# Two more tiles of a layer's pair products in three rounded terms, and squares as the remainder, in a three-layer interaction kernel

## The chip, the cores and the metric

One core of one Trainium2 chip. The metric is the device time of one execution in microseconds. All times below are microseconds unless marked ns.

## What is computed

The input x has 1024 examples, 39 fields and 16 values for each field. Three layers follow, each a sum over pairs of a field of the input and a row of the layer before, with weights and a bias; the outputs of the second and third, summed over the 16 values, are returned.

```python
x0 = x
xk = x
for idx, s in enumerate([128, 128, 128]):
    w = weights[idx].reshape(39, fk, s)      # fk = 39, then 128, 128
    out = jnp.einsum('bid,bjd,ijs->bsd', x0, xk, w) + biases[idx][None, :, None]
    outs.append(out)
    xk = out
return jnp.sum(jnp.concatenate(outs[1:], axis=1), axis=-1)
```

## The kernel before, in words

The 16384 columns (example and value) are taken in 32 chunks of 512, each of four blocks of 128 columns.

**Layer one.** x_i x_j is symmetric, so 780 products are enough. They are laid out by the host in six tiles of 128 products (T0 to T5, `NT`) and a rest of 12 (`REST`). For a tile VectorE multiplies two arrays that SP has loaded (`xs`, `xa`) into one of three buffers `z` (`make_pairs`, L564), and TensorE multiplies it with its weights and adds up in `o0_p` (`layer0`). Four of the tiles do this as one f32 product (L690). The two in `FINE`, T2 and T5, do it in three rounded terms: ScalarE rounds the tile to fp32r (`high_pairs`, L430, `zfh`), VectorE subtracts to get what the rounding left (`low_pairs`, L581, `zfl`), and TensorE does high times high, high times the low part of the weights, and low times high (L682 to L684). The rest is multiplied by VectorE from `xb` to `zb` (L552) three times over, on three ranges of partitions, rounded by ScalarE (L423), its remainder taken by POOL (L345), and one product of TensorE (L675) does all three terms. ScalarE and VectorE then split the sum into a high and a low half, `o0h` (L416) and `o0l` (L571).

**Layer two.** For each block, TensorE makes ten groups q = 0 to 9 of up to four fields, each by three rounded products (L718, L719, L720) into one of six PSUM banks (`RING`). The groups 1, 3, 6, 8 (`ACT_GROUPS`) are scaled by ScalarE into `tm` (L450) and added up by POOL (L369, L381, then L386, L392, L394); the others are scaled and accumulated by VectorE, one instruction of 128x128 for each field (L599, `mac_group`). A TensorE matmul into a bank waits until the group six before has been taken from it.

**Layer three.** A small product by block (`g_sum`, L732 to L734) collects over the values into `gs`; after 40, 80 and 120 blocks 39 f32 products make a batch of outputs (L747), spread over slots 14 to 21 of chunks 10, 20 and 30. The last 8 blocks are the tail: 39 f32 products of 64 columns (L774) when all else is done, then one step of VectorE (L662) and the store.

**The order.** The order of each engine is written out by hand. A chunk has 40 slots, one for each group (slot = 10 x block + q), and each engine runs through the slots of a chunk in the same order. Tables say in front of which slot an engine does another thing, for the layer-one tiles of the chunk after: `DVE_PAIRS` (VectorE makes a tile: the rest at slot 0, then T0 to T5 at 5, 7, 10, 15, 17, 20), `ACT_FINE` and `DVE_FINE` (rounding and subtraction), `PE_PAIRS` (TensorE's product, T0 to T5 at 13, 15, 19, 23, 25, 29, the rest at 30), `ACT_O0` and `DVE_O0` (33 and 35). Chunk 0, which is made in three stages, has tables of its own (`DVE_FIRST`, `PE_FIRST`). Engines wait for each other through semaphores that count up; SP's queue of loads is in order as well, and a load waits there until its buffer has been read. At the start w1 comes in ten parts, each rounded by ScalarE (`high_weights`, L410) and its low part taken by VectorE or POOL (`low_weights`, L242).

Of the kernel before, what the change touches and what calls it, by code (L numbers as in the profile page):

```python
# [77 lines left out]
DVE_WEIGHTS = {2: 6, 5: 8}  # L78
ACT_SUM = 5
# [77 lines left out]
def cin_kernel(nc: bass.Bass, xp, xq, xr, xt, w0, b0, w1, b1, w2, b2, out, tail):  # L157
# [4 lines left out]
    with ctx:  # L162
# [85 lines left out]
        def _(sp):  # L248
            def load_pairs(st):

                c, a, e = STAGES[st]
                cols = slice(c * CH + a, c * CH + e)
                if c == 0:
                    k = 0 if st else 1
                    if st == 0:
# [4 lines left out]
                    for k in range(2):  # L260
                        sp.dma_start(xb0[:, k, a // S:e // S, :],
                                     xr[0:REST, k, cols].rearrange("p (k s) -> p k s", s=S)).then_inc(first_in[st], 16)
# [71 lines left out]
        def _(pool):  # L334
            pool.memset(xe[:, :, 0, :, F:FX].bitcast(f32), 1.0).then_inc(xd_set, 1)
            pool.memset(xe[:, :, 1, :, F:FX].bitcast(f32), 0.0).then_inc(xd_set, 1)
            pool.memset(xd[:, :, :, :, :, :].bitcast(f32), 0.0).then_inc(xd_set, 1)
            for q in range(1, NW, 2):
                low_weights(pool, q)

            def low_rest(c, sums):
# [55 lines left out]
        def _(act):  # L397
# [20 lines left out]
            def high_rest(c):  # L418

                st = LEAD + c  # L420
                act.wait_ge(z_ready, made(st, NT))
                act.wait_ge(z_used, used(st - 1, NT))
                act.activation(zr[:, :], zb[:, :], ACT.Copy).then_inc(zh_ready, 1)  # L423

            def high_pairs(st, t):

                act.wait_ge(z_ready, made(st, t))
                if fined(st, t) > 1:
                    act.wait_ge(z_used, used(*last_fine(st, t)))
                act.activation(zfh[:, :], z[:, (st * NT + t) % ZR, :], ACT.Copy).then_inc(zfh_ready, 1)  # L430

# [100 lines left out]
        def _(dve):
            def make_pairs(st, t):
# [5 lines left out]
                if c == 0 and t == (0 if st else 2):  # L539
                    dve.wait_ge(first_in[st], 64)  # L540
                if t == NT:
                    p = RK if c else REST
                    if c:
                        dve.wait_ge(xb_in, 16 * c)
                    if c == 1:
                        dve.wait_ge(z_used, used(LEAD, NT))
                    elif c:
                        dve.wait_ge(zr_ready, c - 1)
                    to, of = zb[0:p, a:e], [xb[0:p, k, a:e] for k in range(2)]
                    if c == 0:  # L550
                        to, of = to.rearrange("p (k s) -> p k s", s=S), [xb0[:, k, a // S:e // S, :] for k in range(2)]
                    dve.tensor_tensor(to, of[0], of[1], ALU.mult).then_inc(z_ready, 1)  # L552
                    return
# [108 lines left out]
            dve.scalar_tensor_tensor(out=y2t[:, :], in0=b2row[:, :], scalar=float(D), in1=y2_p[0:TAIL, 0:S],  # L662
                                     op0=ALU.mult, op1=ALU.add).then_inc(tail_ready, 1)

        @block.tensor
        def _(pe):
            def layer0(st, t):
# [160 lines left out]
```

## Time and profile before

| | us |
|---|---|
| median of three runs | 1205.28 (1204.66 to 1206.19) |
| the profiled execution | 1203.93 |
| its span, first to last instruction | 1202.1 |
| TensorE busy | 1177.0 |
| VectorE busy | 1053.0 |
| POOL busy | 944.5 |
| ScalarE busy | 783.4 |

The profile comes from one execution, whose own time is 1.35 below the median of the runs. Busy time of TensorE is that of matmuls, which overlap one another; so the price of one is read from the distance between starts and not from its length. A row names the line, the engine, the operation, out<-in, and shapes as partitions x elements. DVE is VectorE, ACT ScalarE, PE TensorE, PEld its weight loads, SPq SP's queue.

### The profile page before, as it was taken

How to read it: one execution, taken by the hardware profiler on the slowest of the kernel's cores; microseconds unless marked ns; L12 is line 12 of the kernel's file. 1: busy time of each engine (PE TensorE's matmuls, PEld its weight loads, DVE VectorE, ACT ScalarE, POOL GpSimd, SP SyncE). 2: the span in 40 equal slices, each digit the busy share in tenths (PEclk: the TensorE clock that was granted, in tenths of full speed). 3: DMA queues.
4: the chain of work that ended last, by engine and by line, in shares of the span. 5: the costliest groups of instructions: out<-in, count | busy, mean ns of one | idle time of the engine just before them, and what ended most of it. 6: DMA issues, size and time to landing. Idle time of an engine off the chain costs nothing.

```text
span 1202.1 us, 20288 instructions
## 1 busy us (share of the span) xinstructions
PE 1177.0 (98%) x5041; PEld 922.7 (77%) x5041; DVE 1053.0 (88%) x3169; ACT 783.4 (65%) x2601; POOL 944.5 (79%) x967
## 2 busy tenths in 40 slices
PE   5999999999999999999999999999999999999997
PEld 4677878777777778777777777787777777777787
DVE  5899999999998399999999998399999999999284
ACT  4477777767676277777676776277676677777173
POOL 5588888888887288888888888288888898888274
PEclk9999999999999999999999999999999999999999
DMA  7532252333322222222233221222222332221000
GB/s 209 174 107 70 79 174 73 90 92 98 98 87 54 62 72 87 83 78 88 91 97 97 93 72 49 87 64 79 89 79 90 95 98 95 70 73 60 12 6 3
DMA packets 97825, 101.50 MB, mean 84 GB/s; under 512 B 42980, under 2 KB 56900, under 8 KB 97580
## 3 DMA queue, kind: packets, MB, share of 16 engines
q1 hardware_dynamic: 96556, 99.15, 27.3%
q10 hardware_dynamic: 1152, 1.06, 0.3%
q8 instruction: 40, 0.66, 0.2%
q14 instruction: 77, 0.63, 0.2%
HBM read 93.88 MB, written 1.05 MB: 79 GB/s over the span
## 4 chain that ended last, share of the span: by engine, by line
PE 93%; DVE 5%; issue 1%; DMA 1%; ACT 1%; SPq 0%; DVEq 0%; ACTq 0%
PE p L718 23%; PE p L720 23%; PE p L719 23%; PE o_p L690 9%; PE p L747 5%; DVE acc L599 3%; PE g_p L732 1%; PE g_p L733 1%; PE g_p L734 1%; DVE z L564 1%; PE o_p L682 1%; PE o_p L684 1%; PE o_p L683 1%; PE p L774 1%; DMA gs<-w 1%
## 5 line engine op out<-in xcount | busy, mean ns | idle before, releaser
L599 DVE SCALAR_TENSOR_TENSOR acc<-p,xn,acc 128x128 f32<-128x128 f32 x2564 | 701.7, 338 | 91.8 <-PE p L720 89.2
L450 ACT ACTIVATE tm<-p,xn 128x128 f32<-128x128 f32 x2044 | 581.9, 368 | 206.8 <-PE p L720 205.8
L718 PE MATMUL p<-w1h,o0h 128*128 128x512 f32 (+1 forms) x1280 | 558.5, 436 | 6.9 <-DVE o0l L571 2.0
L720 PE MATMUL p<-w1h,o0l 128*128 128x512 f32 (+1 forms) x1280 | 499.3, 390 | 0.0
L719 PE MATMUL p<-w1l,o0h 128*128 128x512 f32 (+1 forms) x1280 | 498.8, 390 | 0.0
L381 POOL TENSOR_TENSOR su<-su,tm 128x512 f32<-128x512 f32 x255 | 352.6, 1383 | 86.7 <-issue 32.7
L718 PEld LDWEIGHTS p<-w1h,o0h 128*128 128x128 f32 x1280 | 241.6, 189 | 86.8 <-DVE acc L599 36.0
L719 PEld LDWEIGHTS p<-w1l,o0h 128*128 128x128 f32 x1280 | 241.8, 189 | 69.4 <-issue 29.9
L720 PEld LDWEIGHTS p<-w1h,o0l 128*128 128x128 f32 x1280 | 241.3, 189 | 51.5
L369 POOL TENSOR_TENSOR su<-tm 128x512 f32<-128x512 f32 x128 | 173.8, 1358 | 86.7 <-ACT tm L450 81.8
L564 DVE TENSOR_TENSOR z<-xs,xa 128x512 f32<-128x512 f32 (+2 forms) x204 | 209.1, 1029 | 0.6 <-DMA gs<-xr 0.4
L690 PE MATMUL o_p<-z,w0s 128*128 128x512 f32 (+2 forms) x288 | 139.3, 571 | 10.0 <-DVE z L564 9.9
L386 POOL TENSOR_TENSOR hs<-su 128x256 f32<-128x256 f32 x128 | 123.6, 966 | 10.0
L392 POOL TENSOR_TENSOR hs<-hs,acc 128x256 f32<-128x256 f32 x127 | 94.7, 746 | 15.0 <-DVE acc L599 5.4
L430 ACT ACTIVATE zfh<-z 128x512 fp32r<-128x512 f32 x60 | 37.9, 632 | 98.9 <-DVE z L564 98.9
L438 ACT ACTIVATE t<-p,xn 128x128 f32<-128x128 f32 x128 | 47.0, 368 | 77.6 <-PE p L720 74.8
L355 POOL TENSOR_TENSOR o1l<-o1t,o1h 128x128 fp32r<-128x128 f32 x127 | 74.6, 587 | 16.8
L690 PEld LDWEIGHTS o_p<-z,w0s 128*128 128x128 f32 x288 | 54.7, 198 | 24.3 <-DVE w0s L605 8.3
L747 PE MATMUL p<-gs,w2s 128*128 128x320 f32 x234 | 67.2, 434 | 2.3 <-ACT gs L475 2.3
L599 DVE SCALAR_TENSOR_TENSOR acc<-p,xn,b1row 128x128 f32<-128x128 f32 x128 | 43.7, 342 | 27.8 <-ACT t L438 26.9
L394 POOL TENSOR_TENSOR o1t<-hs 128x128 f32<-128x128 f32 x127 | 58.4, 460 | 10.0
L747 PEld LDWEIGHTS p<-gs,w2s 128*128 128x128 f32 x234 | 44.2, 190 | 19.9 <-ACT gs L475 3.6
(53 smaller groups left out, 727.9 us busy)
## 6 DMA issues: line engine op xcount, KB each, us to landing
xs<-xp SPq DMA_DIRECT2D x187, 256.0 KB, 3.5
xa<-xq SPq DMA_DIRECT2D x93, 256.0 KB, 2.7
xb<-xr SPq DMA_DIRECT2D x31, 304.0 KB
xd<-xe SPq DMA_DIRECT2D x256, 20.0 KB, 2.0
w2s<-w SPq DMA_DIRECT2D x1, 2496.0 KB, 9.3
xn<-xt SPq DMA_DIRECT2D x31, 78.0 KB, 1.8
gs<-w SPq DMA_DIRECT2D x9, 256.0 KB, 7.1
xs<-xp SPq DMA_DIRECT2D x1, 768.0 KB
```

The costliest lines, as they stand in the source:

```text
L369: pool.tensor_tensor(su[:, :], tm[:, 0, :], tm[:, 1, :], ALU.add).then_inc(pool_done, 1)
L381: pool.tensor_tensor(su[:, :], su[:, :], tm[:, k, :], ALU.add).then_inc(pool_done, 1)
L386: pool.tensor_tensor(hs[:, :, :].rearrange("p a s -> p (a s)"), su[:, 0:2 * S], su[:, 2 * S:4 * S], ALU.add).then_inc(pool_done, 1)
L392: pool.tensor_tensor(hs[:, :, :], hs[:, :, :], acc[:, b % 2, :, :], ALU.add).then_inc(pool_done, 1)
L450: mul = act.activation(tm[:, k, S * j:S * j + S], p_p[BANK[g]][:, S * j:S * j + S], ACT.Copy, scale=xn[:, b // BPC % 2, b % BPC, i:i + 1])
L564: dve.tensor_tensor(z[:, v % ZR, 0:e - a], xs[:, t, a:e], xa[:, t // 2, a:e], ALU.mult)\
L599: dve.scalar_tensor_tensor(out=dst, in0=src, scalar=xn[:, b // BPC % 2, b % BPC, i:i + 1], in1=dst if n >= 2 else t0[:, :] if n else b1row ...
L690: pe.matmul(o0_p[:, a:e], at, rows, start=(t == 0), stop=(t == NT)).then_inc(z_used, 1)
L718: pe.matmul(dst, high, wh, start=True, stop=False)
L719: pe.matmul(dst, high, wl, start=False, stop=False)
L720: pe.matmul(dst, low, wh, start=False, stop=True).then_inc(p_ready, 1)
L747: mm = pe.matmul(y2_p[:, 0:n], w2s[:, i, :], gs[:, i, 0:n], start=(i == 0), stop=(i == F - 1))
```

## The change

T1 and T4 are done in three rounded terms as well, so that `FINE` is four of the six tiles, with two buffers for `zfh` and `zfl` in place of one. The pairs are laid out anew, so that the rest holds twelve squares; ScalarE makes them from `xb` by its Square function (rounded for all partitions, and unrounded in place for the range that POOL needs), and VectorE has no instruction for the rest after chunk 0. VectorE makes T0 one chunk earlier, in front of slot 37. All places in the tables move. The tail's products go to two column tiles in turn, even ones to the upper 64 PSUM partitions and odd ones to the lower; ScalarE copies the odd sum out of PSUM and VectorE adds it. Of w1, POOL takes part 8 in place of 9 and VectorE 9 in place of 8, and ScalarE rounds some parts a slot earlier. SP loads the rest's rows once and not in two halves, and the load for a later chunk waits for POOL's use of `xb` (`zr_ready`).

```diff
-DVE_PAIRS = {slot: (n - 1) % NZ for n, slot in enumerate((0, 5, 7, 10, 15, 17, 20))}
-PE_PAIRS = {slot + 8: t for slot, t in DVE_PAIRS.items() if t < NT}
-PE_PAIRS.update({19: 2, 29: 5, 30: NT})
-del PE_PAIRS[18], PE_PAIRS[28]
+DVE_AHEAD = (39, 37)
+DVE_PAIRS = {2: 1, 5: 2, 10: 3, 15: 4, 20: 5}
+PE_PAIRS = {4: 0, 12: 1, 16: 2, 20: 3, 25: 4, 29: 5, 30: NT}
...
-DVE_FIRST.update({24 + n: ((3, (n - 1) % NZ),) for n in range(NZ)})
+DVE_FIRST.update({25 + t: ((3, t),) for t in range(NT)})
...
-FINE = (2, 5)
-ACT_FINE = {12: 2, 22: 5}
-DVE_FINE = {14: 2, 24: 5}
+FINE = (1, 2, 4, 5)
+ACT_FINE = {6: 1, 9: 2, 18: 4, 23: 5}
+DVE_FINE = {9: 1, 12: 2, 22: 4, 25: 5}
...
-ACT_WEIGHTS = {0: (3,), 1: (4, 5), 2: (6,), 3: (7,), 4: (8, 9)}
-DVE_WEIGHTS = {2: 6, 5: 8}
+ACT_WEIGHTS = {0: (3,), 1: (4, 5, 6), 2: (7,), 3: (8, 9)}
+DVE_WEIGHTS = {2: 6, 5: 9}
...
-def last_fine(st, t):
+def fine_before(st, t):
     k = FINE.index(t)
-    return (st, FINE[k - 1]) if k else (st - 1, FINE[-1])
+    return (st, FINE[k - 2]) if k >= 2 else (st - 1, FINE[k - 2])
...
                 if c >= 2:
-                    sp.wait_ge(z_ready, made(st - 1, NT))
-                sp.dma_start(xb[:, :, :], xr[:, :, cols]).then_inc(xb_in, 16)
+                    sp.wait_ge(zr_ready, c - 1)
+                sp.dma_start(xb[:, :], xr[:, cols]).then_inc(xb_in, 16)
...
-            for q in range(1, NW, 2):
+            for q in (1, 3, 5, 7, 8):
                 low_weights(pool, q)
...
             def high_rest(c):
                 st = LEAD + c
-                act.wait_ge(z_ready, made(st, NT))
+                act.wait_ge(xb_in, 16 * c)
                 act.wait_ge(z_used, used(st - 1, NT))
-                act.activation(zr[:, :], zb[:, :], ACT.Copy).then_inc(zh_ready, 1)
+                act.activation(zr[:, :], xb[:, :], ACT.Square).then_inc(zh_ready, 1)
+                act.wait_ge(zh_ready, 2 * c - 1)
+                act.activation(xb[RL:RK, :], xb[RL:RK, :], ACT.Square).then_inc(zh_ready, 1)
...
             def high_pairs(st, t):
+                n = fined(st, t)
                 act.wait_ge(z_ready, made(st, t))
-                if fined(st, t) > 1:
-                    act.wait_ge(z_used, used(*last_fine(st, t)))
-                act.activation(zfh[:, :], z[:, (st * NT + t) % ZR, :], ACT.Copy).then_inc(zfh_ready, 1)
+                if n > 2:
+                    act.wait_ge(z_used, used(*fine_before(st, t)))
+                act.activation(zfh[:, n % 2, :], z[:, (st * NT + t) % ZR, :], ACT.Copy).then_inc(zfh_ready, 1)
...
+            act.wait_ge(y2_summed, len(ENDS))
+            act.activation(y2e[:, :], y2_p[TAIL:2 * TAIL, 0:S], ACT.Copy).then_inc(odd_ready, 1)
...
                     elif slot in DVE_PAIRS and c + 1 < NCH:
                         make_pairs(LEAD + c + 1, DVE_PAIRS[slot])
+                    if slot == DVE_AHEAD[c > 0] and c + 2 < NCH:
+                        make_pairs(LEAD + c + 2, 0)
...
             for i in range(F):
-                mm = pe.matmul(y2_p[0:TAIL, 0:S], gs[:, i, 0:TAIL], w2s[:, i, :], start=(i == 0), stop=(i == F - 1))
+                at = i % 2 * TAIL
+                mm = pe.matmul(y2_p[at:at + TAIL, 0:S], gs[:, i, 0:TAIL], w2s[:, i, :], start=(i < 2), stop=(i >= F - 2))
```

What the tables do to the order is seen in a steady chunk. First VectorE's queue from `o0l` (in front of slot 35) on, before, up to T2 in front of slot 10 (`zb` is the rest, each `z` a tile, `acc` an accumulation for one field):

```order
L571 SCALAR_TENSOR_TENSOR o0l<-o_p,bias,o0h 128x512
L599 SCALAR_TENSOR_TENSOR acc<-p,xn,acc 128x128 x11
L552 TENSOR_TENSOR zb<-xb 76x512
L599 SCALAR_TENSOR_TENSOR acc<-p,xn,b1row 128x128
L599 SCALAR_TENSOR_TENSOR acc<-p,xn,t 128x128
L599 SCALAR_TENSOR_TENSOR acc<-p,xn,acc 128x128 x9
L564 TENSOR_TENSOR z<-xs,xa 128x512
L599 SCALAR_TENSOR_TENSOR acc<-p,xn,acc 128x128 x4
L564 TENSOR_TENSOR z<-xs,xa 128x512
L599 SCALAR_TENSOR_TENSOR acc<-p,xn,acc 128x128 x7
L564 TENSOR_TENSOR z<-xs,xa 128x512
```

The same stretch of VectorE's queue now, up to T1's subtraction in front of slot 9:

```order
L567 SCALAR_TENSOR_TENSOR o0l<-o_p,bias,o0h 128x512
L595 SCALAR_TENSOR_TENSOR acc<-p,xn,acc 128x128 x4
L560 TENSOR_TENSOR z<-xs,xa 128x512
L595 SCALAR_TENSOR_TENSOR acc<-p,xn,acc 128x128 x7
L595 SCALAR_TENSOR_TENSOR acc<-p,xn,b1row 128x128
L595 SCALAR_TENSOR_TENSOR acc<-p,xn,t 128x128
L595 SCALAR_TENSOR_TENSOR acc<-p,xn,acc 128x128
L560 TENSOR_TENSOR z<-xs,xa 128x512
L595 SCALAR_TENSOR_TENSOR acc<-p,xn,acc 128x128 x8
L560 TENSOR_TENSOR z<-xs,xa 128x512
L595 SCALAR_TENSOR_TENSOR acc<-p,xn,acc 128x128 x8
L577 TENSOR_TENSOR zfl<-z,zfh 128x512
```

The rest is gone from slot 0, T0 stands after four accumulations (the tile is that of a chunk later), T1 and T2 follow in front of slots 2 and 5, and a subtraction comes where before only accumulations stood between T1 and T2.

TensorE's queue at the end of slot 11 and in slot 12, before and now:

```order
L732 MATMUL g_p<-xd,o1h 128x320
L733 MATMUL g_p<-xd,o1h 128x320
L734 MATMUL g_p<-xd,o1l 128x320
L718 MATMUL p<-w1h,o0h 128x512
L719 MATMUL p<-w1l,o0h 128x512
L720 MATMUL p<-w1h,o0l 128x512
L690 MATMUL o_p<-z,w0s 128x512
L718 MATMUL p<-w1h,o0h 128x512
```

```order
L734 MATMUL g_p<-xd,o1h 128x320
L735 MATMUL g_p<-xd,o1h 128x320
L736 MATMUL g_p<-xd,o1l 128x320
L683 MATMUL o_p<-zfh,w0fh 128x512
L684 MATMUL o_p<-zfh,w0fl 128x512
L685 MATMUL o_p<-zfl,w0fh 128x512
L720 MATMUL p<-w1h,o0h 128x512
```

Before, the first tile of layer one (T0) stood behind slot 12's group; now the three terms of T1 stand ahead of it, and they wait for the subtraction that VectorE does in front of its slot 9.

## Rows read from the trace of the kernel before

**Rows 1.** The page: busy time with share and instructions; the chain's shares by engine.

```profile
PE 1177.0 (98%) x5041; PEld 922.7 (77%) x5041; DVE 1053.0 (88%) x3169; ACT 783.4 (65%) x2601; POOL 944.5 (79%) x967
...
PE 93%; DVE 5%; issue 1%; DMA 1%; ACT 1%; SPq 0%; DVEq 0%; ACTq 0%
```

**Rows 2.** Windows of chunks 10 and 16: length, then PE, PEld, DVE, ACT, POOL, granted clock.

```profile
370.58:427.82 57.24, 55.88 (x226) 41.75 (x226) 32.61 (x99) 24.68 (x83) 28.31 (x31) 1.00 0.19 55
598.21:632.28 34.07, 34.07 (x148) 26.93 (x148) 32.70 (x100) 24.32 (x82) 29.54 (x31) 1.00 0.28 87
```

**Rows 3.** Timeline of PE, 412.98 to 420: start, length, engine, line, operation.

```profile
412.98 0.39 PE L720 MATMUL p<-w1h,o0l 128*128 128x512 f32 x1
...
414.53 0.40 PE L720 MATMUL p<-w1h,o0l 128*128 128x512 f32 x1
...
415.23 0.40 PE L720 MATMUL p<-w1h,o0l 128*128 128x512 f32 x1
...
419.12 0.40 PE L682 MATMUL o_p<-zfh,w0fh 128*128 128x512 f32 x1
419.35 0.39 PE L683 MATMUL o_p<-zfh,w0fl 128*128 128x512 f32 x1
...
419.80 0.34 PE L718 MATMUL p<-w1h,o0h 128*128 128x384 f32 x1
```

**Rows 4.** Timeline of DVE in chunk 16; xN is a run of N instructions.

```profile
599.71 1.38 DVE L552 TENSOR_TENSOR zb<-xb 76x512 f32<-76x512 f32 x1
...
605.98 1.27 DVE L564 TENSOR_TENSOR z<-xs,xa 128x512 f32<-128x512 f32 x1
607.17 1.89 DVE L599 SCALAR_TENSOR_TENSOR acc<-p,xn,acc 128x128 f32<-128x128 f32 x7
608.99 1.39 DVE L564 TENSOR_TENSOR z<-xs,xa 128x512 f32<-128x512 f32 x1
...
615.53 0.67 DVE L564 TENSOR_TENSOR z<-xs,xa 128x512 f32<-128x512 f32 x1
...
619.77 1.37 DVE L599 SCALAR_TENSOR_TENSOR acc<-p,xn,acc 128x128 f32<-128x128 f32 x5
...
629.16 1.13 DVE L599 SCALAR_TENSOR_TENSOR acc<-p,xn,acc 128x128 f32<-128x128 f32 x4 [0.27 <-PE p L720]
...
630.93 1.64 DVE L599 SCALAR_TENSOR_TENSOR acc<-p,xn,acc 128x128 f32<-128x128 f32 x6
```

**Rows 5.** Timeline of POOL in chunk 16.

```profile
605.42 1.29 POOL L345 TENSOR_TENSOR zr<-zb,zr 12x512 fp32r<-12x512 f32 x1
...
631.89 2.73 POOL L381 TENSOR_TENSOR su<-su,tm 128x512 f32<-128x512 f32 x2 [0.27 <-POOL o1l L355]
```

**Rows 6.** Timeline of PE in chunk 16, at slots 12 and 25.

```profile
607.35 0.39 PE L718 MATMUL p<-w1h,o0h 128*128 128x512 f32 x1
...
619.92 1.02 PE L690 MATMUL o_p<-z,w0s 128*128 128x512 f32 x2
```

**Rows 7.** Groups of DVE in chunk 16: busy, mean ns of one | idle before.

```profile
L564 DVE TENSOR_TENSOR z<-xs,xa 128x512 f32<-128x512 f32 x6 | 6.6, 1102 | 0.0
L581 DVE TENSOR_TENSOR zfl<-z,zfh 128x512 fp32r<-128x512 f32 x2 | 1.5, 758 | 0.0
```

**Rows 8.** Groups of ACT in chunk 16.

```profile
L450 ACT ACTIVATE tm<-p,xn 128x128 f32<-128x128 f32 x65 | 18.6, 368 | 4.6 <-PE p L720 4.6
...
L430 ACT ACTIVATE zfh<-z 128x512 fp32r<-128x512 f32 x2 | 1.3, 631 | 3.5 <-DVE z L564 3.5
```

**Rows 9.** The tail: windows of L774 (PE, PEld, clock), and DVE's timeline behind it.

```profile
1189.20:1192.24 3.04, 3.04 (x14) 3.04 (x15) 0.50 0.07 16
1192.24:1199.40 7.16, 7.16 (x65) 6.92 (x64) 1.00 0.00 0
...
1199.51 0.28 DVE L662 SCALAR_TENSOR_TENSOR y2t<-b2row,p 64x128 f32<-64x128 f32 x1 [11.60 <-PE p L774]
```

**Rows 10.** Timeline of the start: SP's queue, and DVE's part of w1.

```profile
2.68 0.87 SPq L261 DMA_DIRECT2D gs<-xr  x2
...
21.66 1.39 DVE L242 TENSOR_TENSOR w1l<-gs,w1h 128x512 fp32r<-128x512 f32 x1
```

More of the change, by code:

```diff
@@ L219, in cin_kernel @@
         ahead_in = sem("ahead_in")
+        rest_in = [sem(f"rest_in{k}") for k in range(LEAD + 1)]
         first_in = [sem(f"first_in{k}") for k in range(LEAD + 1)]
@@ L259, in load_pairs @@
                     sp.dma_start(xs[:, 2 * k:NT, a:e], xp[:, 2 * k:NT, cols]).then_inc(first_in[st], 16)
[L260 to L262 removed]
+                    sp.dma_start(xb0[:, a // S:e // S, :],
+                                 xr[0:REST, cols].rearrange("p (k s) -> p k s", s=S)).then_inc(rest_in[st], 16)
                     return
                 if c >= 2:
[L265 to L266 removed]
+                    sp.wait_ge(zr_ready, c - 1)
+                sp.dma_start(xb[:, :], xr[:, cols]).then_inc(xb_in, 16)
                 for t in range(NT):
@@ L539, in make_pairs @@
                 if c == 0 and t == (0 if st else 2):
-                    dve.wait_ge(first_in[st], 64)
+                    dve.wait_ge(first_in[st], 32)
                 if t == NT:
[L542 to L552, printed above, removed]
+                    dve.wait_ge(rest_in[st], 16)
+                    at = slice(a // S, e // S)
+                    dve.tensor_tensor(zb0[:, at, :], xb0[:, at, :], xb0[:, at, :], ALU.mult).then_inc(z_ready, 1)
                     return
@@ L578, in low_pairs @@
                 dve.wait_ge(zfh_ready, n)
-                if n > 1:
-                    dve.wait_ge(z_used, used(*last_fine(st, t)))
-                dve.tensor_tensor(zfl[:, :], z[:, (st * NT + t) % ZR, :], zfh[:, :].bitcast(f32), ALU.subtract)\
+                if n > 2:
+                    dve.wait_ge(z_used, used(*fine_before(st, t)))
+                dve.tensor_tensor(zfl[:, n % 2, :], z[:, (st * NT + t) % ZR, :], zfh[:, n % 2, :].bitcast(f32), ALU.subtract)\
                    .then_inc(zfl_ready, 1)
@@ L662, in _ @@
             dve.scalar_tensor_tensor(out=y2t[:, :], in0=b2row[:, :], scalar=float(D), in1=y2_p[0:TAIL, 0:S],
-                                     op0=ALU.mult, op1=ALU.add).then_inc(tail_ready, 1)
+                                     op0=ALU.mult, op1=ALU.add).then_inc(last_ready, 1)
+            dve.wait_ge(last_ready, 3)
+            dve.wait_ge(odd_ready, 1)
+            dve.tensor_tensor(y2t[:, :], y2t[:, :], y2e[:, :], ALU.add).then_inc(tail_ready, 1)
         @block.tensor
@@ L681, in layer0 @@
                         pe.wait_ge(w0f_ready, len(FINE))
-                    pe.matmul(o0_p[:, a:e], w0fh[:, k, :], zfh[:, a:e], start=False, stop=False)
-                    pe.matmul(o0_p[:, a:e], w0fl[:, k, :], zfh[:, a:e], start=False, stop=False)
-                    pe.matmul(o0_p[:, a:e], w0fh[:, k, :], zfl[:, a:e], start=False, stop=False).then_inc(z_used, 1)
+                    pe.matmul(o0_p[:, a:e], w0fh[:, k, :], zfh[:, n, a:e], start=False, stop=False)
+                    pe.matmul(o0_p[:, a:e], w0fl[:, k, :], zfh[:, n, a:e], start=False, stop=False)
+                    pe.matmul(o0_p[:, a:e], w0fh[:, k, :], zfl[:, n, a:e], start=False, stop=False).then_inc(z_used, 1)
                     return
@@ L688, in layer0 @@
                     pe.wait_ge(o0l_ready, st)
-                at, rows = (w0s[:, t, :], z[:, v % ZR, 0:e - a]) if t < NT else (w0s[0:REST, t, :], zb[0:REST, a:e])
-                pe.matmul(o0_p[:, a:e], at, rows, start=(t == 0), stop=(t == NT)).then_inc(z_used, 1)
+                at, rows = (w0s[:, t, :], z[:, v % ZR, 0:e - a]) if t < NT else (w0s[0:REST, t, :], zb0[:, a // S:e // S, :])
+                to = o0_p[:, a:e] if t < NT else o0_p[:, a:e].rearrange("p (k s) -> p k s", s=S)
+                pe.matmul(to, at, rows, start=(t == 0), stop=(t == NT)).then_inc(z_used, 1)
             def consumed(g):
@@ L790 @@
         for k in range(REP):
-            first[F * k:F * k + F, t], second[F * k:F * k + F, t] = f, (f + REP * t + k) % F
+            first[F * k:F * k + F, t], second[F * k:F * k + F, t] = f, (f + REP * t + k + 1) % F
         g = t // 2 * EXTRA + np.arange(EXTRA)
-        first[R3:, t], second[R3:, t] = g, (g + REP * NT + t % 2) % F
+        apart = np.where(np.isin((g + SHIFTS) % F, np.arange(FORMS * EXTRA, F)), SHIFTS, 0)
+        first[R3:, t], second[R3:, t] = g, (g + (apart if t % 2 else REP * NT + 1)) % F
     g = np.arange(FORMS * EXTRA, F)
+    g = np.concatenate([g, (g - SHIFTS) % F])
     for at in (0, RH, RL):
-        first[at:at + REST, NT] = np.concatenate([g, g])
-        second[at:at + REST, NT] = np.concatenate([(g + REP * NT) % F, (g + REP * NT + 1) % F])
+        first[at:at + REST, NT] = second[at:at + REST, NT] = g
         held[at:at + REST, NT] = True
-    rest = np.zeros((RK, 2, N), np.float32)
-    for k, of in enumerate((first, second)):
-        rest[held[:RK, NT], k] = by_field[of[:RK, NT][held[:RK, NT]]]
+    rest = np.zeros((RK, N), np.float32)
+    rest[held[:RK, NT]] = by_field[first[:RK, NT][held[:RK, NT]]]
     arrays = {
```

20 lines of the change are left out of this document (10 added, 10 removed).

## The prediction

> **What bounds the kernel now.** The page first: TensorE is busy for 98% of the span and the chain that ended last runs through it for 93% [rows 1]. So the time is what TensorE has queued, plus what it waits. The windows by chunk say the same of one stage: an ordinary chunk takes 34.07 us with TensorE busy for all of it, and VectorE is busy for 32.70 of them, so it has 1.4 us to spare [rows 2]. A chunk with a batch of layer two in it takes 57.24 us with VectorE at 32.61. TensorE is the bound, but in an ordinary chunk VectorE is nearly one too, and what VectorE makes late, TensorE waits for. I call g9 the work on slot 9 of a chunk, T0 to T5 the six pair tiles of the next chunk.
>
> **What TensorE saves.** Its own timeline gives the price of a tile in both forms [rows 3]. With a full f32 product the third matmul of one group starts at 412.98 and that of the next at 414.53; without one the next step takes 415.23 - 414.53 = 0.70. So the f32 product costs 1.55 - 0.70 = 0.85 us. The three rounded terms run from 419.12 to the next group at 419.80, 0.68, and with the rounding of the rows 0.69. T1 and T4 change form in each of the 30 chunks that make pairs with three terms: 60 x 0.16 = **9.6 us less**.
>
> **What VectorE does in a chunk.** It loses the product of the rest (one instruction of 1.38, [rows 4]) and gets two more subtractions (0.76 each in [rows 7]). That is near equal, so its 32.70 us stay, against a chunk that would shrink to 34.07 - 0.32 = 33.75. In the sum it still fits. What matters is when.
>
> **When VectorE comes to the new subtractions.** TensorE wants T1's low part in front of slot 12, T4's in front of slot 25. In the chunk that starts at 598.21, slot 12 began at 607.35 with no layer-one work yet done in that chunk; slot 4 now has one f32 tile, so TensorE will be there at 607.35 + 0.85 = **608.20**. The tile in front of slot 25 began at 619.92 after three f32 tiles and one of three terms; now two of each stand ahead of it: 619.92 - 0.16 = **619.76** [rows 6].
>
> VectorE takes its queue in order. Between o0l and g9 it had three instructions with two inputs in SBUF beside the accumulations: the rest, T0 and T1. Now it has three again: T0 of the chunk after, T1 and T2. The accumulations ahead of g9 are the same. They started at 607.17 for seven in a row, 0.26 apart ((608.99 - 607.17) / 7), four of them g7's: VectorE was at g9 at 607.17 + 4 x 0.26 = 608.21 [rows 4]. There the new subtraction of T1 stands, and it only starts when TensorE already wants it. Before g22 the count is equal too: it was eight (the rest, T0, T1, T2, T2's low part, T3, T4, T5), and is eight (T0 to T5 and the low parts of T1 and T2). VectorE was at g22 at 619.77 + 0.26 = 620.03, and T4's subtraction starts there, 0.27 after TensorE wants it. The slack of 1.4 us doesn't help: it lies at the end of the chunk, where VectorE has caught up and waits for TensorE (0.27 before g34, at 629.16), and each chunk starts this count anew from there.
>
> **How long a subtraction takes.** The rows show two durations. The product at 615.53 took 0.67. Those that start while POOL is inside an addition end about 0.55 after that addition: POOL's ended at 605.42 + 1.29 = 606.71, the product at 605.98 + 1.27 = 607.25 [rows 4, 5]. So an instruction with two SBUF inputs waits for POOL's running one. The Trainium skill, page "SBUF — State Buffer", section "Who interferes with whom", says so as a rule: a VectorE instruction with two SBUF inputs and a GpSimd one that reads SBUF exclude each other, and the order of issue decides who blocks. By it the two new subtractions meet POOL as the products do, which speaks against this change; the trace agrees, with 0.55 after the release. Low parts took 0.76, the products 1.10 on average [rows 7]. With 0.76, T4's is done at 620.79, 1.03 late; with 1.10 at 621.13, 1.37 late. I take the mean, 1.2, per ordinary chunk, and as ends 0.7 (T1 alone, at the free 0.67: 608.88 - 608.20) and 1.65 (1.38, as the rest: 621.41 - 619.76). T1's wait is inside it: the first wait moves TensorE and gives the later tile the same time.
>
> In the three chunks with layer two its matmuls start at slot 14 and cover T4; T1 stays. It would be 0.77 to 1.11 late: 0.94 each.
>
> So the waits come to 27 x 1.2 + 3 x 0.94 = **35.2 us more**.
>
> **What costs nothing.** ScalarE gets two more roundings and one more square per chunk, 0.63 each by the rounding's row [rows 8], 1.9 in all, on 24.32 of 34.07 [rows 2]; it waited 3.5 us per chunk for VectorE's products there, and these now stand three and four slots ahead instead of two. If that cover goes, POOL's additions come later, and with them the port that VectorE waits for. The rest is read from memory one chunk ahead and squared at slot 2, used at slot 30. On SP's queue the tile loads now stand behind POOL's remainder, which ended at 606.71 [rows 5]; the first of them is needed for the product in front of slot 37, over 20 us later. The wider margin of T0 (made in front of slot 37, used at slot 4) needs nothing. Two buffers for the rounded tiles remove a wait that no row shows.
>
> **The tail.** 78 matmul instructions take 10.20 us: the first 14 in 3.04 at a granted clock of 0.50 (the 1.2 GHz level, after TensorE had stood waiting for the last block), the others in 7.16 at 1.00 [rows 9]. If the two column tiles run side by side, 39 steps remain: 3.04 + 25 x 0.11 = 5.8, 4.4 less. The copy and the addition add about 0.37 (a pass of ScalarE, [rows 8]) after the last matmul, with the 0.28 of the old last step [rows 9] kept. No row of this trace has two matmuls side by side, so the ends are -4.0 and +0.4, and I take the middle, **1.8 less**. The Trainium skill, page "TensorE: Matmul & The Clock Gate", part 3, gives a factor of 2.38 for three column tiles; in proportion 1.59 for two, as an estimate 3.4 less net, and the whole sum would be 1.6 lower. No run here shows it yet.
>
> **The start.** One load less on SP before w1's (0.87 for two) lets the parts go 0.43 earlier; VectorE's part of w1 is three quarters of the one that took 1.39 [rows 10], so 0.35 to 0.9 less; two more subtractions of weights, some 0.28 each by the nearest row [rows 9], come in. Between -1.3 and +0.3; **0.5 less**.
>
> **Sum.** 1203.93 - 9.6 + 35.2 - 1.8 - 0.5 = 1227.2 against the profiled execution (span 1202.1 and 1.8 around it). The median of the runs was 1205.28, 1.35 higher: **1228.6 us, slower**. Its own range: with 0.7 per chunk and the good ends, 1203.9 - 9.6 + 21.0 - 4.0 - 1.3 + 1.35 = 1211; with 1.65 (1.38 at slot 12: 1.39) and the bad ends, 1203.9 - 9.6 + 48.7 + 0.4 + 0.3 + 1.35 = 1245.
>
> **The rivals.**
> 1. *VectorE gets through in time: faster.* If the eight instructions ahead of T4's subtraction all found POOL between two additions, they would cost 8 x 0.67 = 5.4 and not the 1.38 + 6 x 1.10 + 0.76 = 8.7 they took in the chunk before [rows 4, 7]; a saving of 1.2 is enough. One place decides. T0 now comes to VectorE's head at 630.93 + 4 x 0.26 = 631.97, 0.08 after POOL starts an addition at 631.89 [rows 4, 5]. It then waits until that ends, some 1.3 us later (half of 2.73 for two). Were it first, POOL would wait, VectorE would be 1.1 earlier for the whole stretch, T1's part would be ready near 607.9 and T4's near 619.7, and no wait would be left: 1205.3 - 9.6 - 1.8 - 0.5 = **1193.4**, and 1190.4 with the tail and the start at their good ends. Break-even is a wait of 0.32 + 2.3/30 = 0.4 per chunk. For it: 0.08 is small beside what POOL's own rows may shift, and products made earlier in the chunk find other phases. Against it: POOL is busy for 29.54 of 34.07 [rows 2], so most come while it works. Chance 0.36.
> 2. *The wait just eats the gain:* about 0.4 per chunk, **1205**. Only a narrow stretch between the two. Chance 0.08.
> 3. *The change doesn't give TensorE anything:* that three terms need three weight loads where f32 needs two. Rows 3 show steps of 0.23 through them, no gap. With waits as forecast it would be 1228.6 + 9.6 = 1238; inside the slower case, chance 0.03.
>
> **Chances and range.** A measurement of this kernel can tell about 0.2% from no change. Slower 0.56 (the forecast, rival 3 in it), faster 0.36, the same 0.08. Cases of both signs hold most of the chance, so the range takes rival 1 in whole and leaves out only the top of the forecast's: 1190 to 1242.
>
> **What would show it.** In the profile after: in an ordinary chunk TensorE waits in front of the first of the three terms, for VectorE's low part, at slot 12 and again at slot 25, 1.2 us together; ordinary chunks of 34.9 us and not 33.75; chunks with layer two of 57.24 - 0.32 + 0.94 = 57.9; VectorE's T0 at the chunk's end at 1.7 us or more, behind POOL's addition. The tail's matmuls take 5.8 to 10.2. The forecast is wrong if the chunk is at 33.75 with no wait there (rival 1), and its cause would then be read from the durations of T0, T1 and T2 and from when VectorE starts T1's low part.

## The result: 1.8% slower

The changed kernel takes 1227.18 us (median of four runs, 1225.31 to 1229.1), the kernel before 1204.97 beside it (four runs, 1204.12 to 1206.19): a ratio of 1.0184, interval 1.0165 to 1.0202. The forecast was 1228.6 and slower. The trace shows its mechanism in the ordinary chunks, at one place and not at two, but four terms of its sum were off by 1.6 to 5.5 us each, with opposite signs.

The page of the profile after (an execution of 1225.31, span 1223.5), busy time and the chain's shares; it answers to [rows 1]:

```profile
PE 1173.7 (96%) x5101; PEld 927.0 (76%) x5101; DVE 1083.1 (89%) x3201; ACT 830.5 (68%) x2695; POOL 968.3 (79%) x967
...
PE 69%; DVE 25%; issue 4%; DMA 1%; ACT 1%; SPq 0%; DVEq 0%; ACTq 0%
```

TensorE is busy for 3.3 us less and the span is 21.4 longer. VectorE's share of the chain went from 5% to 25%: what TensorE waits for is made there. The view of waits says which product it is:

```profile
PE o_p L683 <- DVE zfl L577: 27.3, 30, 1.1
```

Thirty waits of up to 1.1 us, one in each chunk that makes tiles, all at L683, the first of the three terms, and all for VectorE's subtraction. Windows of the changed kernel's chunks 0, 10 and 16 (columns as in [rows 2]):

```profile
14.19:64.66 50.47, 45.64 (x168) 32.28 (x169) 40.71 (x116) 26.60 (x89) 29.59 (x30) 0.97 0.51 153
380.56:436.62 56.06, 55.26 (x228) 42.17 (x228) 33.13 (x100) 26.30 (x86) 29.58 (x31) 1.00 0.18 53
612.20:647.29 35.09, 34.15 (x150) 27.20 (x150) 33.73 (x100) 25.85 (x85) 30.26 (x31) 1.00 0.27 80
```

An ordinary chunk is 1.02 longer than in [rows 2] (35.09 and 34.07), a chunk with layer two 1.18 *shorter* (56.06 and 57.24), and chunk 0 ends 1.14 later. From the last group on, the tail is 3.67 shorter: 1223.5 - 1209.16 against 1202.1 - 1184.09. Together 27 x 1.02 - 3 x 1.18 + 1.14 - 3.67 = 21.5, where the span grew by 21.4.

Where the wait arises is seen in VectorE's timeline of chunk 16 (it starts at 612.20) beside POOL's and TensorE's:

```profile
611.89 1.76 DVE L560 TENSOR_TENSOR z<-xs,xa 128x512 f32<-128x512 f32 x1
...
616.17 0.82 DVE L560 TENSOR_TENSOR z<-xs,xa 128x512 f32<-128x512 f32 x1
...
618.98 0.73 DVE L560 TENSOR_TENSOR z<-xs,xa 128x512 f32<-128x512 f32 x1
...
621.71 1.60 DVE L577 TENSOR_TENSOR zfl<-z,zfh 128x512 fp32r<-128x512 f32 x1
...
634.25 0.68 DVE L577 TENSOR_TENSOR zfl<-z,zfh 128x512 fp32r<-128x512 f32 x1
```

```profile
611.81 3.00 POOL L380 TENSOR_TENSOR su<-su,tm 128x512 f32<-128x512 f32 x2 [0.27 <-POOL o1l L354]
...
621.48 2.98 POOL L380 TENSOR_TENSOR su<-su,tm 128x512 f32<-128x512 f32 x2
```

```profile
622.11 0.31 PE L736 MATMUL g_p<-xd,o1l 128*128 128x320 f32 x1
623.36 0.50 PE L683 MATMUL o_p<-zfh,w0fh 128*128 128x512 f32 x1 [0.94 <-DVE zfl L577]
623.70 0.40 PE L684 MATMUL o_p<-zfh,w0fl 128*128 128x512 f32 x1
...
635.05 0.43 PE L683 MATMUL o_p<-zfh,w0fh 128*128 128x512 f32 x1
```

T0 comes to VectorE's head 0.08 after POOL has begun (611.89 and 611.81) and takes 1.76. T1's subtraction comes 0.23 after POOL has begun its next pair (621.71 and 621.48), takes 1.60 where T4's at 634.25 takes 0.68, and TensorE stands until 623.36. T4's was done at 634.93, only just in time: its weight load waited 0.20 for it, and the next matmul came 0.04 late. So only T1's wait costs much.

It costs more than the 0.94 of idle time. L683 starts 1.25 after L736; in run 6 below, where nothing waits, it starts 0.15 after. The first matmul behind the wait takes 0.50 and not 0.39, and the next one follows after 0.34 and not 0.23. That is 1.21 of the 1.36 by which this chunk is longer than run 6's 33.73; most of the rest, 0.12, was lost near slot 3 of the chunk, at a PSUM bank that VectorE had not yet taken.

### The profile page after: what moved, and what is told of

Its sections match the earlier page's. It is cut to its first block, busy times and chain, and to the rows that moved or that the text cites. A ratio compares the mean times of both kernels' runs of the same rounds, so it can differ in the third digit from the quotient of the medians.

```text
span 1223.5 us, 20649 instructions
## 1 busy us (share of the span) xinstructions
PE 1173.7 (96%) x5101; PEld 927.0 (76%) x5101; DVE 1083.1 (89%) x3201; ACT 830.5 (68%) x2695; POOL 968.3 (79%) x967
## 3 DMA queue, kind: packets, MB, share of 16 engines
HBM read 89.03 MB, written 1.05 MB: 74 GB/s over the span
## 4 chain that ended last, share of the span: by engine, by line
PE 69%; DVE 25%; issue 4%; DMA 1%; ACT 1%; SPq 0%; DVEq 0%; ACTq 0%
PE p L720 16%; PE p L722 16%; PE p L721 16%; DVE acc L595 15%; DVE z L560 6%; PE p L749 5%; DVE zfl L577 4%; PE o_p L692 3%; PE o_p L683 3%; PE o_p L684 2%; PE o_p L685 2%; PE g_p L734 1%; PE g_p L735 1%; PE g_p L736 1%; DMA gs<-w 1%
## 5 line engine op out<-in xcount | busy, mean ns | idle before, releaser
L720 PE MATMUL p<-w1h,o0h 128*128 128x512 f32 (+1 forms) x1280 | 535.1, 418 | 4.3 <-ACT o0h L415 1.8
L380 POOL TENSOR_TENSOR su<-su,tm 128x512 f32<-128x512 f32 x255 | 344.9, 1353 | 91.5 <-issue 26.9
L720 PEld LDWEIGHTS p<-w1h,o0h 128*128 128x128 f32 x1280 | 241.5, 189 | 74.9 <-DVE acc L595 16.4
L391 POOL TENSOR_TENSOR hs<-hs,acc 128x256 f32<-128x256 f32 x127 | 126.4, 996 | 12.8 <-DVE acc L595 3.3
L385 POOL TENSOR_TENSOR hs<-su 128x256 f32<-128x256 f32 x128 | 114.1, 891 | 10.0
L577 DVE TENSOR_TENSOR zfl<-z,zfh 128x512 fp32r<-128x512 f32 x120 | 117.1, 976 | 0.0
L354 POOL TENSOR_TENSOR o1l<-o1t,o1h 128x128 fp32r<-128x128 f32 x127 | 81.7, 643 | 16.8
L692 PE MATMUL o_p<-z,w0s 128*128 128x512 f32 (+2 forms) x168 | 77.5, 551 | 11.6 <-DVE z L560 11.5
L683 PE MATMUL o_p<-zfh,w0fh 128*128 128x512 f32 x120 | 52.1, 434 | 27.3 <-DVE zfl L577 27.3
L432 ACT ACTIVATE zfh<-z 128x512 fp32r<-128x512 f32 x120 | 77.7, 648 | 0.0
L393 POOL TENSOR_TENSOR o1t<-hs 128x128 f32<-128x128 f32 x127 | 68.0, 536 | 9.9
```

The lines of the kernel that those rows point to most:

```text
L380: pool.tensor_tensor(su[:, :], su[:, :], tm[:, k, :], ALU.add).then_inc(pool_done, 1)
L391: pool.tensor_tensor(hs[:, :, :], hs[:, :, :], acc[:, b % 2, :, :], ALU.add).then_inc(pool_done, 1)
L577: dve.tensor_tensor(zfl[:, n % 2, :], z[:, (st * NT + t) % ZR, :], zfh[:, n % 2, :].bitcast(f32), ALU.subtract)\
L692: pe.matmul(to, at, rows, start=(t == 0), stop=(t == NT)).then_inc(z_used, 1)
L720: pe.matmul(dst, high, wh, start=True, stop=False)
```

## The experiments

The theory: VectorE, held up by POOL, comes to T1's subtraction when TensorE already wants it; the wait shown covers others like it. Its rivals: VectorE is simply short of time; one lost race (T0 at slot 37) decides; the time goes to something else, such as PSUM banks, weight loads, w1's order or the tail. All runs differ from the changed kernel by the edit shown, unless it says otherwise. Lengths of ordinary chunks are the distances between the first groups of two chunks in TensorE's timeline.

**1. TensorE asks later.**

```diff
-PE_PAIRS = {4: 0, 12: 1, 16: 2, 20: 3, 25: 4, 29: 5, 30: NT}
+PE_PAIRS = {4: 0, 14: 1, 18: 2, 20: 3, 27: 4, 30: 5, 31: NT}
```

> The changed kernel with TensorE's five later pieces of layer one moved back (T1 to slot 14, T2 18, T4 27, T5 30, the rest 31; VectorE and ScalarE as in the change). Theory A (TensorE waits because VectorE subtracts T1's low part too late): no wait in front of the three terms, ordinary chunks of 33.75 us (34.07 less two times 0.16) in place of 35.10, about 1190 us in all, faster than before by 1.2%. Rival B (the two added tiles are themselves dearer for TensorE, so the order doesn't matter): ordinary chunks stay near 35.1 and the time near 1227. Rival C (VectorE's whole work is too much for the shorter chunk): the wait only moves, chunks between 34.5 and 35.1.

Measured: 1195.92 (four runs), ratio to the kernel before 0.9926 (0.991 to 0.9943). No wait for a subtraction is left, and VectorE does as much as in the changed kernel. Window of chunk 16, and the largest wait of weight loads:

```profile
597.42:631.47 34.05, 34.05 (x150) 27.16 (x150) 33.57 (x100) 25.84 (x85) 30.29 (x31) 1.00 0.28 82
```

```profile
PEld p L720 <- DVE acc L595: 27.4, 85, 0.8
```

So the wait is one of timing: asking one or two slots later is worth 31 us. VectorE at 33.57 of 34.05 is still late now and then, at banks (L720), which keeps the chunk 0.3 above the 33.75 that was expected; runs 6 and 9 bear this out.

**2. Only T1 asks later.**

```diff
-PE_PAIRS = {4: 0, 12: 1, 16: 2, 20: 3, 25: 4, 29: 5, 30: NT}
+PE_PAIRS = {4: 0, 14: 1, 16: 2, 20: 3, 25: 4, 29: 5, 30: NT}
```

> The changed kernel with T1 alone moved back, from slot 12 to slot 14. Theory A as the prediction had it (T4's low part is late too, and T1's wait covers it): T1's wait of 1.3 goes, but T2 at slot 16 then waits about 0.7 and T4 at slot 25 some 0.4 more, ordinary chunks near 34.9. Rival D (T1's wait is the only one): chunks of 33.75, about 1190 us.

Measured: 1225.71 (one run); a chunk takes 35.11, as long as in the changed kernel. TensorE's timeline of one chunk (it starts at 611.66), at T1, T2 and T4:

```profile
623.10 0.39 PE L683 MATMUL o_p<-zfh,w0fh 128*128 128x512 f32 x1
625.92 0.50 PE L683 MATMUL o_p<-zfh,w0fh 128*128 128x512 f32 x1 [0.56 <-DVE zfl L577]
...
634.47 0.50 PE L683 MATMUL o_p<-zfh,w0fh 128*128 128x512 f32 x1 [0.20 <-DVE zfl L577]
```

T1 waits no more, T2 and T4 do. In the changed kernel they were late as well, and T1's wait gave them the time: such waits cover one another, and don't add up.

**3. Two tiles in three terms, in the new order.**

```diff
-FINE = (1, 2, 4, 5)
-ACT_FINE = {6: 1, 9: 2, 18: 4, 23: 5}
-DVE_FINE = {9: 1, 12: 2, 22: 4, 25: 5}
+FINE = (2, 5)
+ACT_FINE = {9: 2, 23: 5}
+DVE_FINE = {12: 2, 25: 5}
```

> The changed kernel with T1 and T4 as full f32 products again (no rounding, no subtraction for them), all else as in the change. Theory A: no wait at slot 12, ordinary chunks of 34.07, as before the change (33.75 and two times 0.16); with the tail's gain of 3.7 and shorter chunks with layer two, about 1197 us. Rival B: if the three terms were the dearer form, ordinary chunks here are shorter than those without waits (e1) and not longer.

Measured: 1198.39 (one run), nearly all chunks of 34.13 to 34.16, none of the waits. The loss comes with the two added tiles, whose subtractions are what TensorE waits for. The rest of the change (squares by ScalarE, the new order, the tail) is worth 6.7 us against the kernel before in the same batch (1205.09): in the tail and in the chunks with layer two, which take 55.65 to 55.86 here, and not in the ordinary ones.

**4. The tail and w1's order as before.**

```diff
-ACT_WEIGHTS = {0: (3,), 1: (4, 5, 6), 2: (7,), 3: (8, 9)}
-DVE_WEIGHTS = {2: 6, 5: 9}
+ACT_WEIGHTS = {0: (3,), 1: (4, 5), 2: (6,), 3: (7,), 4: (8, 9)}
+DVE_WEIGHTS = {2: 6, 5: 8}
...
-                at = i % 2 * TAIL
-                mm = pe.matmul(y2_p[at:at + TAIL, 0:S], gs[:, i, 0:TAIL], w2s[:, i, :], start=(i < 2), stop=(i >= F - 2))
+                mm = pe.matmul(y2_p[0:TAIL, 0:S], gs[:, i, 0:TAIL], w2s[:, i, :], start=(i == 0), stop=(i == F - 1))
...
```

> The changed kernel with the tail in one column tile and w1's parts in the order of before. Ordinary chunks unchanged at 35.10. Theory: the tail's matmuls take 10.2 us again and the time from the last group to the end grows by 3.7; the first chunk changes by less than 1 us, and group 8 of the first block starts about 0.9 later. In all 3.5 to 4.5 us slower than the change. Rival: the tail gained from another cause (less idle time ahead of it), and comes out nearly the same.

Measured: 1230.84 (one run), 3.7 more than the median of the changed kernel; chunks of 35.1. The tail's 78 matmuls take 10.97 and not 5.94, also more than the 10.20 of the kernel before: the granted clock was still 0.50 at 1219, 3.7 into them, where it rose after 3.04 in [rows 9]. From the last group on, the tail is 5.2 longer than in the profile of the changed kernel, where 3.7 was expected. Chunk 0 takes 50.48, and took 50.47 with the other order of w1. TensorE's timeline, first here, then of the changed kernel:

```profile
1215.34 10.97 PE L771 MATMUL p<-w2s,gs 128*64 128x128 f32 x78 [0.53 <-ACT gs L477]
```

```profile
1214.52 5.94 PE L777 MATMUL p<-w2s,gs 128*64 128x128 f32 x78 [0.53 <-ACT gs L477]
```

**5. T0 two slots later, out of POOL's way.**

```diff
-DVE_AHEAD = (39, 37)
+DVE_AHEAD = (39, 39)
```

> The change with one edit: every later chunk's first squares (T0) are made two slots later, before group 39 instead of before group 37, so that they no longer begin inside one of GpSimd's double-length additions. If one lost race decides (the first rival of the prediction: T0 takes 1.76 us instead of 0.73, and that one microsecond is what makes T1's subtraction late), T1's wait falls from 1.3 us to about 0.3, an ordinary chunk from 35.10 to 34.1 us, and the kernel to about 1200 us. If VectorE is late by what GpSimd blocks all along the row, and T1's subtraction waits for GpSimd's addition whatever VectorE did before, the microsecond that T0 gains is spent ahead of T1: T1 waits 1.1 to 1.3 us, a chunk takes 34.9 to 35.1, and the kernel 1221 to 1227 us.

Measured: 1227.89 (one run), chunks of 35.1: no gain. VectorE's timeline of chunk 16, which starts at 612.95 here; then POOL's:

```profile
613.69 0.73 DVE L560 TENSOR_TENSOR z<-xs,xa 128x512 f32<-128x512 f32 x1
...
615.89 1.05 DVE L560 TENSOR_TENSOR z<-xs,xa 128x512 f32<-128x512 f32 x1
...
618.98 1.49 DVE L560 TENSOR_TENSOR z<-xs,xa 128x512 f32<-128x512 f32 x1
...
622.47 1.60 DVE L577 TENSOR_TENSOR zfl<-z,zfh 128x512 fp32r<-128x512 f32 x1
```

```profile
615.64 0.74 POOL L385 TENSOR_TENSOR hs<-su 128x256 f32<-128x256 f32 x1
...
618.63 1.30 POOL L368 TENSOR_TENSOR su<-tm 128x512 f32<-128x512 f32 x1 [0.55 <-ACT tm L452]
...
622.24 2.97 POOL L380 TENSOR_TENSOR su<-su,tm 128x512 f32<-128x512 f32 x2
```

T0 wins its race: 0.73 and not 1.76. But T1 now takes 1.05 (0.82 in the changed kernel) and T2 1.49 (0.73), 0.99 more together, since both come into POOL's next additions. T1's subtraction starts 9.52 into the chunk, where it started 9.51, again 0.23 after POOL. The microsecond is lost again at the next two products, and the rival of the one race falls.

**6. POOL's additions made small.**

```diff
-                pool.tensor_tensor(su[:, :], tm[:, 0, :], tm[:, 1, :], ALU.add).then_inc(pool_done, 1)
+                pool.tensor_tensor(su[:, 0:16], tm[:, 0, 0:16], tm[:, 1, 0:16], ALU.add).then_inc(pool_done, 1)
...
-                    pool.tensor_tensor(su[:, :], su[:, :], tm[:, k, :], ALU.add).then_inc(pool_done, 1)
+                    pool.tensor_tensor(su[:, 0:16], su[:, 0:16], tm[:, k, 0:16], ALU.add).then_inc(pool_done, 1)
...
-                pool.tensor_tensor(hs[:, :, :].rearrange("p a s -> p (a s)"), su[:, 0:2 * S], su[:, 2 * S:4 * S],
+                pool.tensor_tensor(hs[:, 0, 0:16], su[:, 0:16], su[:, 0:16],
                                    ALU.add).then_inc(pool_done, 1)
...
-                pool.tensor_tensor(hs[:, :, :], hs[:, :, :], acc[:, b % 2, :, :], ALU.add).then_inc(pool_done, 1)
+                pool.tensor_tensor(hs[:, :, 0:16], hs[:, :, 0:16], acc[:, b % 2, :, 0:16], ALU.add).then_inc(pool_done, 1)
```

> The change with its own slots, but four of GpSimd's five kinds of additions in a block work on 16 columns instead of 256 to 512 (most of the sums over ScalarE's fields are left out of the output); every instruction of VectorE, ScalarE and TensorE stays. If GpSimd's blocking of VectorE is what makes the subtractions late, T1's subtraction ends before TensorE asks for it, nothing waits, and a chunk takes 33.75 to 33.9 us: 1184 to 1190 us. If VectorE is simply short of time by the length of its own instructions (23 subtractions and groups, counted at their free durations), half of the wait or more stays: a chunk of 34.4 to 35.1 us, 1205 to 1225 us.

This kernel leaves most of the sums over ScalarE's fields out of its output; every instruction of VectorE, ScalarE and TensorE stays.

Measured: 1179.53 (one run), below the range expected, since chunk 0 (46.28 and not 50.47) and the chunks with layer two got shorter as well. Every ordinary chunk takes 33.73 and every one with layer two 54.73, without a wait, with the slots of the changed kernel. Windows of chunks 16 and 10:

```profile
586.65:620.38 33.73, 33.73 (x150) 27.34 (x150) 30.70 (x100) 25.62 (x85) 11.79 (x30) 1.00 0.29 83
363.29:418.02 54.73, 54.73 (x228) 42.18 (x228) 30.80 (x100) 26.18 (x86) 11.88 (x30) 1.00 0.19 54
```

Groups of VectorE in chunk 16 (busy, mean ns of one, idle before), of the changed kernel and then of this run:

```profile
L560 DVE TENSOR_TENSOR z<-xs,xa 128x512 f32<-128x512 f32 x7 | 8.5, 1211 | 0.0
L577 DVE TENSOR_TENSOR zfl<-z,zfh 128x512 fp32r<-128x512 f32 x4 | 3.9, 976 | 0.0
```

```profile
L562 DVE TENSOR_TENSOR z<-xs,xa 128x512 f32<-128x512 f32 x7 | 5.0, 710 | 0.0
L579 DVE TENSOR_TENSOR zfl<-z,zfh 128x512 fp32r<-128x512 f32 x4 | 3.0, 752 | 0.0
```

The same eleven instructions take 8.0 us and not 12.4. VectorE is not short of time by its own work; it is short by what POOL holds back. This is the rule that the prediction drew from the Trainium skill, page "SBUF — State Buffer", section "Who interferes with whom", and here POOL's instructions were made short and VectorE's left: the trace agrees, 1211 ns against 710 for a product.

**7 and 8. Run 1, with the subtractions for the new weights later in chunk 0; then T0 at slot 39 as well.**

```diff
-                        if slot == 13:
-                            dve.wait_ge(w0h_ready, 1 + len(FINE))
+                        if slot == 32:
                             for k, t in enumerate(FINE):
                                 dve.tensor_tensor(w0fl[:, k, :], w0s[:, t, :], w0fh[:, k, :].bitcast(f32), ALU.subtract)\
                                    .then_inc(w0f_ready, 1)
+                        if slot == 13:
+                            dve.wait_ge(w0h_ready, 1 + len(FINE))
```

> The run with all later slots (e1_all_later), and the four subtractions that make the fine tiles' weights moved from slot 13 of chunk 0, where TensorE's next groups wait for VectorE, to slot 32, where VectorE waits for TensorE. If those four (0.89 us with what is ahead of them) are what lengthens chunk 0 against the kernel before, chunk 0 ends at about 63.6 us instead of 64.67, and the kernel takes 1194.8 us. If chunk 0 is longer for another reason (w1's new order, a transfer), nothing moves: 1195.9.

> The run before with T0 at slot 39 as well. If the 0.3 us by which a chunk of e1_all_later is still over TensorE's own 33.75 is banks that come free late because T0 is blocked at slot 37, a chunk takes 33.75 to 33.95 us and the kernel 1187 to 1192 us. If the blocking only moves to another slot, it stays at 34.05, and 1194.8 us.

Measured: 1196.23 (ratio 0.9922, 0.9907 to 0.9937) and 1195.13 (0.9912, 0.9895 to 0.9928), against 1195.92 without either: no difference that these runs can tell. Ordinary chunks stay at 34.0 to 34.2, so for run 8 the second branch of its expectation held. Chunk 0 took 49.06 in the first profile and 50.20 in the second, with the same instructions in it, so a single profile doesn't price an edit there.

**9. Three tiles in three terms, asked for late.** Run 8 with T1 back to one f32 product, for which TensorE comes at slot 12 again.

```diff
-PE_PAIRS = {4: 0, 14: 1, 18: 2, 20: 3, 27: 4, 30: 5, 31: NT}
+PE_PAIRS = {4: 0, 12: 1, 18: 2, 20: 3, 27: 4, 30: 5, 31: NT}
...
-FINE = (1, 2, 4, 5)
-ACT_FINE = {6: 1, 9: 2, 18: 4, 23: 5}
-DVE_FINE = {9: 1, 12: 2, 22: 4, 25: 5}
+FINE = (2, 4, 5)
+ACT_FINE = {9: 2, 18: 4, 23: 5}
+DVE_FINE = {12: 2, 22: 4, 25: 5}
```

> The run e8_late_w0fl_39 with three fine tiles (2, 4 and 5) instead of four: T1 goes back to one matmul in full float32, so TensorE's own work in a chunk grows by 0.16 us, to 33.9, and VectorE has one subtraction less. If the 0.3 us per chunk that the versions with late slots are over 33.75 is VectorE's lateness, which GpSimd's blocking makes, one subtraction less removes most of it and the chunk takes 33.9 to 34.0 us: 1190 to 1194 us. If the remaining 0.3 us is something else (the order of the slots, weight loads), the chunk grows by the 0.16 to 34.2 us: 1199 us.

Measured: **1188.09** (five runs, 1185.28 to 1189.53), ratio 0.9852 (0.9835 to 0.9869): better than both kernels, and below the range expected. Window of chunk 16:

```profile
592.73:626.58 33.85, 33.85 (x149) 27.16 (x149) 32.98 (x100) 25.37 (x84) 29.71 (x31) 1.00 0.27 82
```

TensorE has 0.12 more to do than with four (33.85 and 33.73) and waits for nothing in the chunk. VectorE is at 32.98 and not 33.57. So the last 0.3 us of run 1 was VectorE's lateness, as expected.

**10. The tail's two column tiles alone, in the kernel before.** The edit is the tail's part of the change.

> The kernel before with the tail's two column tiles alone. If matmuls into different columns of TensorE run side by side, the 78 matmuls of the tail take about 6 us instead of 10.2, one copy and one addition are added (0.6 us), and the kernel takes 1201.0 to 1201.6 us (3.4 to 4 less). If they run one after the other, the tail is 0.4 us longer: 1205.4 us.

Measured: 1202.73 (ten runs), ratio 0.9978 (0.9969 to 0.9987): 2.4 us less, not 3.4 to 4. Windows of its tail (PE, PEld, granted clock), and of the changed kernel's:

```profile
1191.00:1193.00 2.00, 1.75 (x16) 1.75 (x18) 0.50 0.11 24
1193.00:1195.00 2.00, 2.00 (x24) 2.00 (x22) 0.50 0.01 1
1195.00:1198.40 3.40, 3.21 (x46) 2.97 (x42) 0.83 0.00 0
```

```profile
1214.10:1216.30 2.20, 1.78 (x18) 1.78 (x20) 0.50 0.07 15
...
1218.00:1220.40 2.40, 2.40 (x44) 2.22 (x40) 1.00 0.00 0
```

At the full clock a matmul instruction takes 2.40 / 44 = 0.055, half of the 0.110 in [rows 9]: two column tiles do run side by side. But here the clock stayed at 0.50 (the 1.2 GHz level) past 1195, longer than in the changed kernel, so the 78 take 6.96 and not 5.94. The gain depends on when the clock comes back.

## Why the prediction came out, step by step

- **TensorE's saving.** 0.16 per tile was forecast, so a chunk of 33.75 without waits. Run 6 shows 33.73. From three tiles to four the step is 0.12.
- **VectorE's place in its queue.** T1's subtraction was forecast 10.00 into the chunk (608.21 - 598.21), as TensorE wants it; it came at 9.51. Its duration was put at 0.76 to 1.10; it took 1.60, behind POOL. The wait per ordinary chunk was sized 1.2 and is 35.09 - 33.75 = 1.34: 27 x 0.14, **4 us too little**. That it came so near is in part luck: the 1.2 was worked out on T4's subtraction at slot 25, and nearly all of the time is lost at T1's, which was put at 0.77 to 1.11 and cost 1.21.
- **Two waits, at slots 12 and 25.** The text let T1's wait give the later tile the same time, but still expected to see two. There is one that counts, at slot 12; run 2 shows the others behind it.
- **Chunks with layer two: the step that failed.** 57.9 was forecast, 56.06 measured, 3 x 1.84 = **5.5 us too much**. The step took 57.24 as work and added a wait of 0.94. But TensorE is busy for 55.88 of the 57.24 in [rows 2]: 1.36 were waits already, and they could go as well as come. Run 6 puts it higher: without a wait this chunk takes 54.73 with four tiles in three terms, so 57.24 - 0.32 - 54.73 = 2.19 of the step were time lost to waits. The waits of that chunk in the kernel before, and of chunk 10 in the changed one:

```profile
PE p L747 <- ACT gs L475: 0.8, 1, 0.8
PE p L718 <- DVE acc L599: 0.5, 1, 0.5
```

```profile
PE p L720 <- DVE acc L595: 0.5, 1, 0.5
PE o_p L683 <- DVE zfl L577: 0.3, 1, 0.3
```

  Layer two's wait for ScalarE's copy (0.8) is gone, and the subtraction adds only 0.3. Run 3, with two tiles in three terms as before, takes 55.65 to 55.86 and hasn't that wait either, so it's the rest of the change (the new order, the squares by ScalarE) that shortens this chunk, and not the form of the two tiles. Which part of it moved the copy was not tried by itself.
- **What costs nothing.** ScalarE, SP's queue and the wider margins cost nothing that shows: run 6 has all of them, run 9 most, with POOL at its full work, and in neither does TensorE wait in an ordinary chunk.
- **The tail.** Forecast -1.8, the middle between -4.0 and +0.4; measured -3.67, near the good end. Part of that is the one profile: in the others with two column tiles (runs 1 to 3 and 5 to 10) this stretch is 2.1 to 4.0 shorter than before, and run 10 gained 2.4. The Trainium skill's factor for three column tiles (page "TensorE: Matmul & The Clock Gate", part 3), put in proportion, had given -3.4 as an estimate; at one and the same granted clock the rows show a factor of 2.0 for two, above the 1.59 in proportion.
- **The start.** Forecast -0.5; chunk 0 ended 1.14 later. Chunk 0 took 49.23 in the kernel before and 50.91 in run 10, which has the same code there; 49.61 to 50.60 in the five profiles with the new weights' four subtractions at slot 13 and POOL at its full work (the changed kernel, runs 1, 2, 4, 5), and 49.06, 50.20 and 49.07 with them later (runs 7 to 9). The difference lies inside what the same code shows, and what the change does to the start isn't settled.
- **Rival 1.** The race at T0 was lost by 0.08, as it said, and T0 took 1.76. That it decides is wrong: run 5 wins it and gains nothing. The time this rival gave, 1193, was reached by another way, later slots for TensorE (1195.92, then 1188.09).
- **Rivals 2 and 3** fall: 1.34 a chunk is far from rival 2's 0.4, and the 33.73 in run 6 has the three terms' weight loads in it.

The mechanism of the ordinary chunks was right, but that the sum came within 1.4 us is luck. The errors cancel: +4 and +1.6 (the start) against -5.5 and -1.9.

## What to carry to other kernels

When one engine's instructions hold up another's, as POOL's hold up VectorE's here, count an instruction at its blocked duration, and ask how late the queue is at the place where the result is wanted; free time over the whole stage says nothing of it. Before taking work off the helper engine, ask later: the consumer's slots moved by two turned 1.8% slower into 0.7% faster, and giving one subtraction back made it 1.5%. A stage's length holds waits already, and a sum that starts from it must split them off first.

## What had not been expected

- What VectorE gained in one place, the next meetings with POOL took back. In run 5 T0 got 1.03 shorter, T1 and T2 0.99 longer, and T1's subtraction met POOL at the same 0.23 as without the edit.
- In chunk 0 the granted clock falls for a few microseconds, at a place that wanders. Windows of TensorE in the kernel before and in the changed one:

```profile
24.00:28.00 4.00, 3.48 (x15) 0.61 0.12 22
...
30.00:32.00 2.00, 2.00 (x9) 1.00 0.16 27
```

```profile
24.00:28.00 4.00, 2.89 (x17) 1.00 0.13 21
...
30.00:32.00 2.00, 2.00 (x6) 0.50 0.19 37
```

  Before, it fell at 24 to 28, where TensorE also waits; after, at 30 to 32, in a dense row of groups, six matmuls in 2 us where nine went before. In run 10 it was at 0.50 from 30 to 34. That is probably one source of chunk 0's spread: 50.91 there and 49.23 before, with the same code.
